# A depthwise 7x7 convolution on TensorE: three f32 matmuls per channel and strip in place of eighteen f16 ones

**Profile.** One profiled execution on the slowest core, in us unless ns is written; L12 is line 12 of the kernel. 1 busy time (PEld: TensorE's weight loads), 2 busy tenths in 40 slices (PEclk: granted clock), 3 DMA queues, 4 the chain that ended last, 5 costly groups with the idle time before them and its releaser, 6 DMA issues. The chain is left out here.

```text
span 3792.7 us, 100190 instructions
## 1 busy us (share of the span) xinstructions
PE 2936.9 (77%) x28695; PEld 2557.8 (67%) x28695; DVE 2563.5 (68%) x8195; ACT 2191.5 (58%) x5951; POOL 1844.4 (49%) x1899
## 2 busy tenths in 40 slices
PE   0266767999999999999999999307989898935565
PEld 0266666777777777777777777206989898934554
DVE  6899996888888888888888888485545454412222
ACT  0133333888888888888888888303555555522222
POOL 0377773444444444444444444226656665303444
PEclk9999999999999999999999999758999999968899
DMA  7344442333333333333333333328484848356654
GB/s 291 142 149 146 141 138 78 71 76 77 77 77 76 77 76 77 77 77 77 76 76 76 77 76 78 100 55 151 123 158 134 167 134 159 95 218 247 247 191 183
DMA packets 660342, 457.27 MB, mean 121 GB/s; under 512 B 312231, under 2 KB 591034, under 8 KB 652843
## 3 DMA queue, kind: packets, MB, share of 16 engines
q1 hardware_dynamic: 644062, 354.44, 36.9%
q10 hardware_dynamic: 16128, 100.67, 6.9%
HBM read 271.28 MB, written 170.15 MB: 116 GB/s over the span
## 5 line engine op out<-in xcount | busy, mean ns | idle before, releaser
L843 ACT ACTIVATE at_p<-at_p,at_top 128x256 f32<-128x256 f32 x2048 | 1018.3, 499 | 257.1 <-DVE at_top L756 226.5
L756 DVE CUSTOM_DVE_ANT_0 at_p<-at_s,nbias 128x256 f32<-128x256 f32 x2048 | 751.4, 414 | 276.4 <-issue 147.7
L1193 PE MATMUL cv_cp<-cv_tk,cv_xc 128*128 128x96 f16 (+1 forms) x4608 | 691.5, 259 | 114.9 <-issue 55.5
L1193 PEld LDWEIGHTS cv_cp<-cv_tk,cv_xc 128*128 128x128 f16 x4608 | 549.4, 157 | 117.9 <-issue 110.0
L1193 PE MATMUL cv_cp<-cv_tk,cv_xl 128*128 128x36 f16 (+1 forms) x4608 | 622.5, 220 | 5.1 <-issue 5.1
L886 POOL TENSOR_TENSOR at_rb<-at_rec,half 128x256 f32<-128x256 f32 x256 | 158.4, 619 | 895.4 <-DVE at_rec L771 895.4
L1193 PEld LDWEIGHTS cv_cp<-cv_tk,cv_xl 128*128 128x128 f16 x4608 | 564.9, 154 | 9.2 <-issue 6.3
L676 PE MATMUL at_ptp<-ident,at_p 128*128 128x128 f32 x4096 | 531.5, 273 | 1.9 <-ACT at_pt L851 1.3
L676 PEld LDWEIGHTS at_ptp<-ident,at_p 128*128 128x128 f32 x4096 | 470.7, 141 | 29.4 <-ACT at_p L843 2.6
L1169 POOL TENSOR_TENSOR cv_raw<-cv_raw,mean 128x1024 f32<-128x1024 f32 x80 | 244.6, 3058 | 356.9 <-DMA cv_raw<-x_halo 356.9
L843 ACT ACTIVATION_READ_ACCUMULATOR at_p<-at_p,at_top 128x1 f32 x2048 | 385.7, 188 | 0.0
(11 more groups left out here) (148 smaller groups left out, 6253.0 us busy)
## 6 DMA issues: line engine op xcount, KB each, us to landing
cv_raw<-x_halo SPq DMA_DIRECT2D x80, 512.0 KB, 6.1
st_x<-in_x_dram SPq DMA_DIRECT2D x8, 4096.0 KB, 12.2
no_x<-in_x_dram SPq DMA_DIRECT2D x512, 64.0 KB
zn_transposed<-no_z ACTq DMA_DIRECT2D x64, 512.0 KB, 3.2
at_znt<-zn_transposed SPq DMA_DIRECT2D x256, 128.0 KB, 2.2
at_x<-in_x_dram SPq DMA_DIRECT2D x512, 64.0 KB
x_rows<-at_x SPq DMA_DIRECT2D x512, 64.0 KB
x_halo<-at_x SPq DMA_DIRECT2D x512, 64.0 KB
```

What stands on the lines that cost most here:

```text
L756: last = dve.tensor_tensor_reduce(out=probs[u % 2][:, h, j, :], in0=s_ps[h][:, j, :], in1=b["nbias"][:, j, h, :], scale=1.0, scalar=3.0e38 ...
L843: last = act.activation(row, row, ACT.Exp, scale=-1.0, bias=top[u % 2][:, j, h:h + 1], accum_out=tot[u % 2][:, j, h:h + 1])
L1193: last = nc.tensor.matmul(to, blocks, taps, start=last is None, stop=(high == 1 and arow == 2 and side == 1))
```

**Old kernel.**

- time, median of 3: 3792.74 us (3787.9 to 3802.26)
- the profiled execution's own time: 3794.79 us
- its span: 3792.7 us
- mean granted TensorE clock (share of full): 0.95
- busy PE / DVE / ACT / POOL (share of the span): 77% / 68% / 58% / 49%
- first transfer of the convolution issued: at 2529.73 us
- first matmul of the convolution: at 2581.47 us
- last transfer of the convolution, first of the output stage issued: at 3353.21, 3357.55 us
- product of hidden and gate on DVE, 128x512 (L1289): 746 ns
- gate on ACT, 128x512 (L1236): 696 ns
- HBM read / written: 271.28 / 170.15 MB

**Task.**

```python
    x = x + _L0_conv_ref(_gn(x), ...)
    x = x + _L1_conv_ref(_gn(x), ..., 8)
...
        gate_A = jax.nn.sigmoid(ifft_real(gA_f[None] * x_f))
        gate_B = jax.nn.sigmoid(ifft_real(gB_f[None] * x_f))
        a_spatial = ifft_real(jnp.broadcast_to(A_f[None], (B, H, W, C)))
        b_spatial = ifft_real(B_f[None] * x_f)
        a_t = a_spatial * gate_A
        b_t = b_spatial * gate_B
        ...
        log_values = log_z + jnp.log(jax.nn.softplus(h_tilde_seq) + EPS)
        log_h = heinsen_scan_log(log_coeffs, log_values)
        h_final = jnp.exp(log_h[-1])
        return h_final @ W_out + b_out
```

**Change tried.** The inputs stay f32 and are no longer normalised before the matmul. The attention writes x minus a first mean (`dev`) to the halo tensor instead of x; the corner stage folds 1/sigma of the second normalisation into the taps, builds two tables of them in memory, and makes a bias per channel of what is left of the mean, which the gate adds by ACT's bias and the product by DVE's scalar. Both therefore work on one channel (128 elements) at a time instead of four. A strip is loaded as three tiles: the block's 128 pixels, the 3 rows above and below (96 partitions), and the 3 columns left and right (84 partitions); POOL has no part in the stage any more. A chunk's taps take 28 transfers for each 8 channels instead of 8. The setup loses the search for the largest tap (a round trip through memory).

```diff
@@ corner_stage: tables of scaled taps, bias per channel
+            ch.step(dve.tensor_scalar(taps[:, :, :], b["raw"][:, :, :], rs[:, 0, G:G + 1], None, ALU.mult))
...
+            for wm in range(BW):
+                lo, hi = max(0, BW - 1 - R - wm), min(BW, BW + R - wm)
+                u0 = lo + wm - (BW - 1 - R)
+                last = dve.tensor_copy(fa[:, wm, :, :, lo:hi], by_u[:, :, :, u0:u0 + hi - lo])
...
@@ conv_stage, sync: a strip's loads
+                sp.dma_start(xa[k][:, :, :, :].rearrange("p a b c -> p a (b c)"),
+                             rows(0, BH, 0, BW).rearrange("h m a b c -> (h m) a (b c)")).then_inc(x_in[k], 16)
+                for i, h0 in enumerate((-R, BH)):
+                    sp.dma_start(xb[k][i * R * BW:(i + 1) * R * BW].rearrange("p a b c -> p a (b c)"),
+                                 rows(h0, R, 0, BW).rearrange("h m a b c -> (h m) a (b c)")).then_inc(x_in[k], 16)
...
+                        sp.dma_start(xc[k][i * WROWS:(i + 1) * WROWS, :, t0:t1, :].rearrange("p a b c -> p a (b c)"), of)\
+                            .then_inc(x_in[k], 16)
...
@@ the taps of 8 channels: 8 + 6 + 14 transfers
                 for hm in range(BH):
+                    sp.dma_start(ta[g][hm * BW:(hm + 1) * BW, :, o0:o1].rearrange("p c r k u -> p c (r k u)"),
+                                 fa[:, :, t0:t0 + o1 - o0].rearrange("c w t x -> w c (t x)")).then_inc(t_in[g], 16)
+                for i in range(R):
...
+                for j in range(WROWS):
...
@@ the order of the queue in a chunk
+                    turn = s == STRIPS - 1 and not last
+                    if s >= 1:
+                        store(q, s - 1, 1)
+                    for g in range(TGS):
+                        if g == TGS // 2 + 1:
+                            store(q, s, 0)
+                        if turn:
+                            hold(sp, group_done, q * (STRIPS * GPS) + (s * GPS + (g + 1) * (TG // EG)), sp_passed)
+                            kernels(q + 1, g)
+                    if not last or s + 2 < STRIPS:
+                        if not turn:
+                            hold(sp, group_done, q * (STRIPS * GPS) + (s + 1) * GPS, sp_passed)
+                        load(q + (s + 2) // STRIPS, (s + 2) % STRIPS)
+                store(q, STRIPS - 1, 1)
+
+            load(0, 0)
+            for g in range(TGS):
+                sp.wait_ge(zeroed, 3 * g + 3)
+                kernels(0, g)
+            load(0, 1)
@@ products of one channel and strip
-                for high, parts in ((0, (0, 1)), (1, (0,))):
-                    for mr, nr, orow, arow in rows3:
-                        for side, x in enumerate((xc[k], xl[k])):
-                            blocks = x[:, high, arow:arow + SROWS, :, cl].rearrange("p a b -> p (a b)")
-                            for part in parts:
...
-                                last = nc.tensor.matmul(to, blocks, taps, start=last is None,
-                                                        stop=(high == 1 and arow == 2 and side == 1))
+                x = [t[k][:, :, :, cl].rearrange("p a b -> p (a b)") for t in (xa, xb, xc)]
+                taps = [t[cl // TG][:, cl % TG].rearrange("p r k u -> p (r k u)") for t in (ta, tb, tc)]
+                nc.tensor.matmul(out.rearrange("p r k u -> p (r k u)"), x[0], taps[0], start=True, stop=False)
+                rows = pair(out[:, 0:R].rearrange("p r k u -> p (r k u)"), (BH - R) * 2 * BW)
+                nc.tensor.matmul(rows, x[1], taps[1], start=False, stop=False)
+                cols = pair(out.rearrange("p r k u -> p (r k) u")[:, :, 0:R], BW - R)
+                return nc.tensor.matmul(cols, x[2], taps[2], start=False, stop=True)
@@ gate (ACT) and product (DVE), by channel
+                for e in range(EG):
+                    last = act.activation(h[v][:, part + e, :].rearrange("p (a b) -> p a b", b=BW), cp[g % EGS][:, e, :, 0, :],
+                                          ACT.Sigmoid, bias=cga[:, g * EG + e:g * EG + e + 1])
...
+                for e in range(EG):
+                    to = h[v][:, part + e, :].rearrange("p (a b) -> p a b", b=BW)
+                    last = dve.scalar_tensor_tensor(to, cp[g % EGS][:, e, :, 1, :], cgd[:, g * EG + e:g * EG + e + 1], to,
+                                                    ALU.add, ALU.mult)
```

More of the change, by code:

```diff
@@ L101, in sem @@
             return ctx.enter_context(nc.semaphore(name))
[L103 to L116, removed]
+        w_in, pool_chain, chain, raw_in = sem("w_in"), sem("su_pool"), sem("su_chain"), sem("su_raw")
         block = ctx.enter_context(nc.Block())
@@ L142, in _ @@
             ch = Chain(dve, chain)
-            dve.memset(flat[:, :, :], 0.0).then_inc(flat_ready, 1)
             dve.wait_ge(raw_in, 32)
-            ch.step(dve.scalar_tensor_tensor(scaled[:, :, :], raw[:, :, :], -1.0, raw[:, :, :], ALU.mult, ALU.max))
-            dve.tensor_reduce(peak[:, :], scaled[:, :, :], AX.X, ALU.max).then_inc(peak_ready, 1)
+            ch.link(dve.tensor_reduce(b["ksum"][:, :], b["raw"][:, :, :], AX.X, ALU.add))
             dve.wait_ge(w_in, 16 * 11)
             ch.link(dve.tensor_scalar(b["wq"][:, :], b["wq"][:, :], -1.0 / float(DH) ** 0.5, None, ALU.mult))
[L150 to L170, removed]
         @block.gpsimd
@@ L538, in attention_stage @@
         x1 = [sb(f"at_x1{s}", [P, WT, C]) for s in range(2)]
-        dev = sb("at_dev", [P, WT, C])
+        dev = [sb(f"at_dev{s}", [P, WT, C]) for s in range(2)]
         sq = sb("at_sq", [P, WT, C])
@@ L594, in store @@
                     sp.dma_start(row_of(nat[t], r), x1[s][:, t, :]).then_inc(stored[s], 16)
-                    sp.dma_start(row_of(halo[t], r + BH), x1[s][:, t, :].rearrange("p (q c) -> p q c", c=CCH))\
+                hold(sp, acc_done, r + 1, sp_passed)
+                for t in range(WT):
+                    sp.dma_start(row_of(halo[t], r + BH), dev[s][:, t, :].rearrange("p (q c) -> p q c", c=CCH))\
                         .then_inc(stored[s], 16)
@@ L889, in accumulate @@
             def accumulate(r, u):
-                flat_dev, flat_sq = (x[:, :, :].rearrange("p t c -> p (t c)") for x in (dev, sq))
+                s = u % 2
+                flat_dev, flat_sq = (x[:, :, :].rearrange("p t c -> p (t c)") for x in (dev[s], sq))
                 pool.wait_ge(x1_ready, r + 1)
@@ L928, in corner_stage @@
         gsum = sb("co_gsum", [P, 2, G])
-        tot = sb("co_tot", [P, 2, G])
-        rs = sb("co_rs", [P, 4, G])
+        tot = sb("co_tot", [P, 2, G + 1])
+        rs = sb("co_rs", [P, 4, G + 1])
+        by_c = sb("co_byc", [P, 2, G, GC])
+        taps = sb("co_taps", [C, 2, TAPS * TAPS])
+        fa = sb("co_fa", [C, BW, TAPS, 2, BW])
+        fc = sb("co_fc", [C, 2 * R, TAPS, 2, 2 * R])
+        shift = sb("co_shift", [C, 2])
+        shifts = sb("co_shifts", [C, 2, P])
         m0 = sb("co_m0", [P, G])
@@ L970, in _ @@
             sp.wait_ge(halo_done, 32)
+            sp.wait_ge(tables_ready, 4)
+            sp.dma_start(d["fa"].rearrange("c w t x -> c (w t x)"), fa[:, :, :, :, :].rearrange("c w t k u -> c (w t k u)"))\
+                .then_inc(tables_out, 16)
+            sp.dma_start(d["fc"].rearrange("c w t x -> c (w t x)"), fc[:, :, :, :, :].rearrange("c w t k u -> c (w t k u)"))\
+                .then_inc(tables_out, 16)
+            sp.wait_ge(tables_out, 32)
         @block.vector
@@ L987, in _ @@
             ch.step(dve.reciprocal(rs[:, 0, :], rs[:, 3, :]))
-            for t, src in ((b["gn_a"], rs[:, 0, :]), (b["mean0"], m0[:, :])):
+            ch.step(dve.tensor_scalar(taps[:, :, :], b["raw"][:, :, :], rs[:, 0, G:G + 1], None, ALU.mult))
+            dve.tensor_scalar(shift[:, :], b["ksum"][:, :], tot[:, 0, G:G + 1], rs[:, 0, G:G + 1], ALU.mult, ALU.mult)\
+                .then_inc(shift_ready, 1)
+            dve.wait_ge(tables_ready, 2)
+            by_u = taps[:, :, :].rearrange("p k (t u) -> p t k u", u=TAPS)
+            for wm in range(BW):
+                lo, hi = max(0, BW - 1 - R - wm), min(BW, BW + R - wm)
+                u0 = lo + wm - (BW - 1 - R)
+                last = dve.tensor_copy(fa[:, wm, :, :, lo:hi], by_u[:, :, :, u0:u0 + hi - lo])
+            last.then_inc(tables_ready, 1)
+            for i in range(R):
+                n = i + 1
+                dve.tensor_copy(fc[:, i, :, :, 2 * R - n:2 * R], by_u[:, :, :, 0:n])
+                n = R - i
+                last = dve.tensor_copy(fc[:, R + i, :, :, 0:n], by_u[:, :, :, TAPS - n:TAPS])
+            last.then_inc(tables_ready, 1)
+            dve.wait_ge(shift_ready, 1)
+            dve.tensor_copy(shifts[:, :, :], shift[:, :].unsqueeze(2).to_broadcast([C, 2, P])).then_inc(shift_ready, 1)
+            for t, src in ((b["gn_a"], rs[:, 0, 0:G]), (b["mean0"], m0[:, :])):
                 ch.step(dve.tensor_scalar(t[:, :].rearrange("p (g c) -> p g c", c=GC),
                                           src.unsqueeze(2).to_broadcast([P, G, GC]), 1.0, None, ALU.mult))
```

(164 more changed lines are left out.)

142 lines of the change are left out of this document (32 added, 110 removed).

**Effect.** Slower: a run takes 3.1% more time than it did.

The kernel after the change takes 3911.03 us (3909.28 to 3912.16) against 3790.32 us; the recorded ratio of the runs is 1.0312, 95% interval 1.0289 to 1.0335. It is slower.

A forecast was written before the change was run, and what follows sets the result against it. PE was taken to bound the old convolution, ACT and DVE the new: 528 us of strips plus seams, about 640, 187 less; with some 8 us of setup, 3793 - 195 gives about 3600 us, range 3500 to 3690.

The forecast's parts named there:

- What bounds the kernel before: Old convolution, about 827 us: PE sets the pace, f16 matmuls 73 ns apart, 18 per channel of a strip, 1.32 us.
- the forecast's sum for the stage: New convolution: 528 us for 16 strips plus losses at start, turns and tail, about 640 us, 187 less than before.
- A product would take 0.46 us: New convolution on PE: three f32 matmuls, 544 columns at 0.84 ns, about 0.46 us; a 32-channel strip about 15 instead of 42.
- ACT and DVE would set a strip of 33 us: New convolution: the ACT and DVE loop over half a strip, 16.5 us with handovers, remains; 33 us per strip, 528 for 16.
- The seams: Convolution transfers: first two strips lose about 55 us, each of three turns about 16, the tail 10.
- The 0.47 us of the forecast: Shortest transfer issue elsewhere, cited from the profile; at about 0.5 us, a chunk's 112 tap issues take 53 us of one queue.
- The 17 us for a strip's inputs: Convolution loads: a strip's inputs, 5 MB, take some 17 us of the queue.
- The setup's round trip: Setup: the change loses a round trip of some 8 us.
- the additions that attention and corner hide: Attention and corner stages: the work added there is hidden and costs no time.
- The strongest way to slower: Convolution: strided f32 weights and falling clock; needs four times 0.46 us per product, 1.84 us, about 3950 us total; slower 0.03.

**Why the prediction was wrong.**

*What bounds the kernel before.* The forecast took PE to set the pace of the old convolution, with one f16 matmul per 73 ns, 1.32 us for the product of one channel and strip. That was right.

*The main cause of the measured outcome* has two halves. PE's pace did not change: 18 f16 matmuls took 1.32 us, the three f32 matmuls take 1.32 us, 42 us a strip either way, so nothing was gained to pay with. And the taps of a chunk, 112 transfers on one queue, make each of the three turns between chunks lose 58 us, where a chunk before lost 20 to 25. The start loses 86, with the same queue of taps ahead of the second strip's inputs, which only the trace shows. With no taps moved at the turns, and nothing else changed, the kernel took 3733.6 us, 1.9% less than before by the recorded ratio; with only the 14 narrow transfers of each 8 channels (6 partitions) left out there, 3758.6 us. Those 152 us are more than the whole slowdown of 121. With only the stride of the weights taken away it took 3828.8 us, still 0.6% more than before.

Against the forecast's sum for the stage, 640 us, the measured 955.6 has 150 us more for the strips (42.4 instead of 33, sixteen times), 126 for the turns (58 instead of 16), 31 for the start (86 instead of 55) and 7 for the tail: 314, the whole miss.

*A product would take 0.46 us.* This step failed, twice over. Two rows of the attention, each with two records of 256 columns, 0.43 us apart, were read as two matmuls each, 0.84 ns a column. Each was one matmul: an f32 matmul leaves two records in these traces, as 1024 for 512 products show, and `wq` is applied once per image row. A column costs 1.7 ns, 544 columns 0.91 us; measured without a stride, 0.98. Second, the weights are 128 values 128 bytes apart, and the sum had no term for loading them. A load then starts every 0.22 us whatever the columns, six a product, 1.32 us; with the weights read from neighbouring values, and nothing else changed, the product took 0.98 us. The trace of before could have shown the first: the count of a line against the loops of the code.

The Trainium skill (SBUF — State Buffer, section "Door 1: The DMA port swizzle") says that SBUF has lines of 16 bytes, that consecutive accesses to one line run at full rate and that each access to a new line pays; 4 f32 values are as far as one can stride for free. The runs agree in kind: at a step of 128 bytes a load started every 0.22 us, at a step of 4 bytes a matmul with its load took no more than 0.10 us a record at 96 columns. At what step between 4 and 128 bytes the cost sets in, no run here shows.

*ACT and DVE would set a strip of 33 us.* They never came to it, with PE at 42.4. With the stride and the taps of the turns both taken away a strip took 35.3 us and the kernel 3619.9 us. That is close to the 3600 forecast partly by luck: PE took 0.98 us a product, not 0.46, the start still lost its 86 us, and the turns lost nothing where the sum had 48. The loop itself was priced too high: it needs about 14.5 us for a half strip, not 16.5, in good part because DVE's passes over 128x2048 values took 2.29 us and not the 3.1 of the kernel before. By the forecast's own 33 us a strip, the misread records alone would have cost nothing, for 31.5 us of PE still lie under it; by the measured 29, PE would just bound. The stride of the weights and the taps' queue made the forecast wrong.

*The seams.* That 112 issues on one queue cost time at the start and the turns was seen, but mis-sized: about 0.5 us each and 16 us a turn were taken, the 16 without a working. For the 14 transfers of 16 partitions in 8 channels' taps that fits (6.8 us, 0.49 each); the 14 of 6 partitions took 0.88 each. So eight channels' taps need 19.4 us of the queue, over the 10.6 us of their products, and the inputs and stores behind them slip as well: 58 us a turn, 86 at the start instead of 55. The 0.47 us of the forecast stands in none of the rows that it names; it is the pace of the first transfers of the setup, and the row that it did name, 24 transfers in 28.5 us, had 1.19 each. The 17 us for a strip's inputs has no row either; their 15 transfers held the queue 14.1 us (2691.00 to 2705.12).

The stores, which the change moved to the same queue, matter little beside that: with them alone put back on ACT's queue the kernel took 3901.1 us, 10 less.

*The rest.* The setup's round trip (8 forecast, 9.6 measured) and the additions that attention and corner hide were right.

*The strongest way to slower* named strided f32 weights and a falling clock, asked for four times 0.46 us, and had no taps in it. The product came to 2.9 times 0.46, a factor of 2.1 from the misread records (0.46 to 0.98 us) and of 1.35 from the stride (0.98 to 1.32). At 1.32 us it already costs what the old product did, and the 123 us more that the seams cost make the kernel slower; four times was not needed. Its chance of 0.03 was that of one mechanism large enough to eat the whole gain alone, where two smaller ones were enough.

**What to carry to other kernels.**

Before a matmul is priced from the trace, divide the records of its line by the times the code runs it; f32 matmuls have two. Count the weight loads as a term of their own, and look at the step between the weights: a tile laid out for its transfers, with the channel innermost, hands TensorE a strided operand. Fewer, larger products that need more, smaller transfers move the work to the queue that issues them; price each shape of transfer by its own row, and compare the queue's time for a group with the engine's.

**What was not expected of the hardware.**

- The time for which a transfer holds the queue does not follow its bytes. In the kernel after, transfers of 16 partitions held it 0.49 us each and a store of 1 MB with nothing to wait for 0.38 us; those of 6 partitions, with at most 15.8 KB, held it 0.88 us, and the side columns of the inputs, of 14 partitions, half of them 14 KB and half 210, 1.03 us (12 in 12.39 us). While the 6-partition ones were issued the transfer engines were busy 0.08 of the time. Whether the number of partitions or the pattern of addresses makes the difference, no run here shows.
- DVE's passes of two operands over 128x2048 values took a mean of 3.06 and 3.10 us in the old convolution, where POOL worked beside them, and 2.29 us in the new one, where POOL does nothing. The Trainium skill (SBUF — State Buffer, section "SBUF: two separate sides") says that DVE with two SBUF inputs and a GpSimd operation that reads SBUF lock a shared pair of ports against each other for a whole instruction. The trace of the kernel before agrees: a DVE pass with no POOL beside it took 2.29 us (all nine after POOL's last piece); of two that overlap, the one that started second took longer (start, us):

```profile
3214.79 2.44 POOL L1169 TENSOR_TENSOR cv_raw<-cv_raw,mean 128x1024 f32<-128x1024 f32 x1
3215.23 4.16 DVE L1304 SCALAR_TENSOR_TENSOR cv_h<-cv_h,cv_soft 128x2048 f32<-128x2048 f32 x1 [5.29 <-ACT cv_soft L1246]
...
3251.90 2.29 DVE L1298 SCALAR_TENSOR_TENSOR cv_soft<-cv_h 128x2048 f32<-128x2048 f32 x1
3251.99 4.42 POOL L1169 TENSOR_TENSOR cv_raw<-cv_raw,mean 128x1024 f32<-128x1024 f32 x1
...
3279.88 2.29 DVE L1298 SCALAR_TENSOR_TENSOR cv_soft<-cv_h 128x2048 f32<-128x2048 f32 x1
```

- PE's granted clock had a mean of 0.87 over a chunk with a turn, in which PE stopped for up to 22 us at a time (full is 2.4 GHz, the lower level 1.2), and was 1.00 over a chunk without taps at its turn, in which it never stopped. For the same products PE was busy 180.6 us in the one and 170.0 in the other, so about 11 of a turn's 58 us are work at the lower level.
